# Norm rates behind the matmuls, B picked on TensorE, whole expert chunks, bf16 bias rows and a new order in a one-layer Perceiver block

### What is the reference?

```python
x = x + xattn(layernorm(x), ctx, mask)        # softmax(x ctx^T / 16, masked) ctx
x = x + mamba(layernorm(x), ...)
x = x + ffn(layernorm(x), ...)

def mamba(x):                                 # 512 channels, 16 states
    hidden, gate = split(x @ in_proj_w)
    u = silu(conv4(hidden) + conv_b)
    dt, Bm, Cm = rms of split(u @ x_proj_w, [128, 144])
    dt = softplus(dt @ dt_proj_w + dt_proj_b)
    s_t = exp(dt * A) * s_{t-1} + (dt * u) * Bm     # per channel and state
    y = sum_n(s_t * Cm) + u * D_param
    return (y * silu(gate)) @ out_proj_w

def ffn(x):                                   # every expert is 176 wide
    scores = softmax(x @ gate_w.T)            # 16 experts, top 6, renormalised
    out = sum_e combine[:, e] * ((silu(x @ g_e) * (x @ u_e)) @ w2_e)
    return out + shared swiglu (2 x 176 wide)
```

### What was edited?

- The rate of the first norm (with the 1/16 of attention) is applied as the scale of the softmax exponentials, and the rate of the third norm inside the router's exponential, the experts' tanh and their weights; before both matmuls only the mean is taken off.
- The router leaves out the division of its scores by their sum.
- For half 0, the first eight states of B are copied to all partitions by eight multiplies on TensorE; the other three quarters of B and C still go through DRAM, in another order.
- The two shared experts come first in the order of pairs. The columns of all pairs form one ring and are cut in whole chunks of 128: 25 chunks instead of 27 a half.
- The bias rows are split in three bf16 parts, stacked on 96 partitions, and added by one bf16 multiply.
- The keys are stored so that each load has one run of 4 KB a partition. Ten of 19 warm-up multiplies go.
- The calls are put in another order on TensorE, ScalarE, VectorE and GpSimd.

```diff
@@ norms, router, experts
+            def centre0(b):
+                dve.wait_ge(var_ready, b + 1)
+                v.tensor_scalar(xn_sb[:, b, :], x_sb[:, b, :], mv[:, b, 0, 0:1], None, ALU.subtract).then_inc(xn_ready, 1)
             def norm2(b):
-                ln_apply(2, b, x2_sb[:, b, :])
+                dve.wait_ge(xT_psum, B + b + 1)
+                dve.wait_ge(var_ready, 2 * B + b + 1)
+                v.tensor_scalar(xn_sb[:, b, :], x2_sb[:, b, :], mv[:, b, 2, 0:1], None, ALU.subtract).then_inc(xn_ready, 1)
...
-                                 bias=nma[:, :] if first else nm[:, b:b + 1], scale=SCALE, accum_out=sum4[:, b, j:j + 1]).then_inc(s["probs_ready"], 1)
+                                 bias=nma[:, :] if first else nm[:, b:b + 1], scale=rstd[:, b, 0:1], accum_out=sum4[:, b, j:j + 1]).then_inc(s["probs_ready"], 1)
...
-                    a.activation(tg[:, k % 4, :], gu_ps(k)[:, 0:I], ACT.Tanh, scale=0.5).then_inc(s["tg_ready"], 1)
+                    a.activation(tg[:, k % 4, :], gu_ps(k)[:, 0:I], ACT.Tanh, scale=half_rate[:, b:b + 1])\
+                        .then_inc(s["tg_ready"], 1)
...
-                v.reciprocal(exr[:, :], exs[:, :]).then_inc(s["exr_ready"], 1)
-                v.tensor_scalar(sc[:, 0:E], ex[:, :], exr[:, 0:1], None, ALU.mult).then_inc(s["sc_ready"], 1)
@@ TensorE: B, bias rows, chunks
+            def pick_B():
+                pe.wait_ge(s["bcT_ready"], 1)
+                pT_copied(pe, 0, KB // 2 - 1)
+                for n in range(NH):
+                    last = t_.matmul(in_ps[:, n * T:(n + 1) * T], ident[0:2 * N, n:n + 1].to_broadcast([2 * N, P]),
+                                     bcT[:, 0, :], start=True, stop=True)
+                last.then_inc(s["picked"], 1)
...
-                t_.matmul(z_ps(b).rearrange("p (c t) -> p c t", c=CT), rows_sb[:, 1, :], tile_rows, start=True, stop=False)
+                t_.matmul(z_ps(b).rearrange("p (c t) -> p c t", c=CT), row_parts[:, 1, :], tile_rows, start=True, stop=False)
...
-                for c, (lo, m) in enumerate(HC):
-                    last = t_.matmul(acc_ps[:, b * D:(b + 1) * D], hT[0:m, k % 2, c * P:(c + 1) * P],
-                                     w2_sb(p)[0:m, c, :], start=(p == 0 and c == 0),
-                                     stop=(p == PAIRS - 1 and c == 2))
+                for q, c in enumerate(CHUNKS[p]):
+                    m = chunk_rows(c)
+                    last = t_.matmul(acc_ps[:, b * D:(b + 1) * D], hT[0:m, k % 2, q * P:(q + 1) * P],
+                                     w2_sb(p)[0:m, q, :], start=(c == 0), stop=(c == ENDS[-1] - 1))
@@ TensorE: order of calls
             warm_up(9, ident[:, :], acc_ps)
-            warm_up(2, ident[:, :], acc_ps)
             mask_bias(0, 0)
+            xT(0, 0)
+            mask_bias(0, 2)
             mask_bias(0, 1)
-            xT(0, 0)
+            scores(0, 0)
             mask_bias(0, 3)
-            scores(0, 0)
-            mask_bias(0, 2)
             scores(0, 1)
-            warm_up(8, ident[:, :], acc_ps)
             scores(0, 2)
+            scores(0, 3)
             transposes(0, 0)
             transposes(0, 1)
-            scores(0, 3)
...
+            turn_bc(0)
             dt_bias(0)
-            turn_bc(0)
             dt_proj(0)
-            mask_bias(1, 3)
+            pick_B()
             mask_bias(1, 2)
             scores(1, 2)
+            mask_bias(1, 3)
             scores(1, 3)
...
             in_proj(1)
             conv(1)
+            gate_proj(1, 0)
+            gate_proj(1, 1)
+            x_proj(1)
             sum_states(3)
             sum_states(4)
-            gate_proj(1, 0)
-            x_proj(1)
             sum_states(5)
-            gate_proj(1, 1)
+            turn_dt(1)
             turn_y(0)
-            out_proj(0)
+            dt_proj(1)
+            turn_bc(1)
             sum_states(6)
             sum_states(7)
             turn_y(1)
-            turn_dt(1)
+            out_proj(0)
             out_proj(1)
-            dt_proj(1)
-            turn_bc(1)
             xT(2, 0)
             router(0)
...
```

More of the change, by code:

```diff
@@ L31, in build, with chunk_rows @@
     TOPK = 6
-    HC = [(0, P), (P, P), (2 * P, 2 * I - 2 * P)]
+    ENDS = [2 * I * (p + 1) // P for p in range(PAIRS)]
+    ENDS[-1] = -(-2 * I * PAIRS // P)
+    CHUNKS = [range(a, b) for a, b in zip([0] + ENDS, ENDS)]
+    RING = 4
+    FFN_LOADS = [16 * (3 if p == PAIRS - 1 else 2) for p in range(PAIRS)]
+    def chunk_rows(c):
+        return min(P, 2 * I * PAIRS - c * P)
     SCALE = float(D) ** -0.5
@@ L133, in build @@
         half_b = sb("half_b", [P, CT])
-        rows_sb = sb("rows_sb", [CT, 2, P])
-        half_ident = sb("half_ident", [CT, CT])
+        ROWS = 3 * 32
+        rows_sb = sb("rows_sb", [ROWS, 2, P])
+        row_parts = sb("row_parts", [ROWS, 2, P], BF16)
+        pick_some = sb("pick_some", [ROWS, CT])
+        pick = sb("pick", [ROWS, CT], BF16)
+        half_pick = sb("half_pick", [ROWS, CT], BF16)
         negA_sb = sb("negA_sb", [P, CT, N])
@@ L239, in build @@
         s = {}
-        for name in """zeroed ident_ready mask_ready ones_ready consts_ready
+        for name in """zeroed ident_ready mask_ready ones_ready consts_ready floor_ready
                 half_ready A_exp A_ready pads_ready dA0_ready
@@ L309, in _ @@
             load_ctx(0)
+            sp.dma_start(rows_sb[:, :, :], rows).then_inc(ld_rows, 16)
             sp.dma_start(x_sb[:, 1, :], x[1]).then_inc(ld_x[1], 16)
@@ L323, in load_w2 @@
             def load_w2(p):
[L324 to L327, removed]
+                first, n = CHUNKS[p][0], len(CHUNKS[p])
+                rest = chunk_rows(CHUNKS[p][-1])
+                whole = n if rest == P else n - 1
+                sp.dma_start(w2_sb(p)[:, 0:whole, :],
+                             w2[first * P:(first + whole) * P, :].rearrange("(c k) d -> k c d", k=P)).then_inc(ld_ffn[p], 16)
+                if whole < n:
+                    sp.dma_start(w2_sb(p)[0:rest, whole, :], w2[(first + whole) * P:, :]).then_inc(ld_ffn[p], 16)
             def spread_bc(b):
@@ L334, in spread_bc @@
                 sp.wait_ge(bc_saved, 16 * (b + 1))
-                for q in range(QUARTERS):
+                for q in range(QUARTERS) if b else (1, 2, 0, 3):
                     sp.dma_start(bc_sb[b][:, q * QUARTER:(q + 1) * QUARTER],
@@ L375, in rsqrt_var @@
                 pool.wait_ge(var_ready, B * l + b + 1)
-                g.tensor_scalar(ve[:, b, l:l + 1], mv[:, b, l, 1:2], LN_EPS, None, ALU.add).then_inc(ve_ready, 1)
+                if l == 0:
+                    g.tensor_scalar(ve[:, b, l:l + 1], mv[:, b, l, 1:2], LN_EPS, float(D), ALU.add,
+                                    ALU.mult).then_inc(ve_ready, 1)
+                else:
+                    g.tensor_scalar(ve[:, b, l:l + 1], mv[:, b, l, 1:2], LN_EPS, None, ALU.add).then_inc(ve_ready, 1)
                 pool.wait_ge(ve_ready, B * l + b + 1)
@@ L613, in hT_copy @@
                     act.wait_ge(s["w2_done"], k - 1)
[L614 to L619, removed]
+                n, rest = len(CHUNKS[p]), chunk_rows(CHUNKS[p][-1])
+                whole = n if rest == P else n - 1
+                last = a.copy(hT[:, k % 2, 0:whole * P], tr_ps[:, 0:whole * P])
+                if whole < n:
+                    last = a.copy(hT[0:rest, k % 2, whole * P:n * P], tr_ps[0:rest, whole * P:n * P])
+                last.then_inc(s["hT_ready"], 1)
             xT_copy(0, 0)
             softmax_exp(0, 0, 2)
+            softmax_exp(0, 2, 4)
             rescale()
-            softmax_exp(0, 2, 4)
             pT_copy(0, 2)
             pT_copy(0, 3)
-            decay_rates()
             xT_copy(0, 1)
@@ L646, in _ @@
             xT_copy(1, 1)
+            hpad_copy(1)
             decays(0, 3, 0)
-            hpad_copy(1)
             conv_tanh(1, 0)
-            decays(0, 3, 1)
             squares(1)
             gate_tanh(1)
+            decays(0, 3, 1)
             yT_copy(0)
-            yT_copy(1)
             softplus_exp(1)
             softplus_ln(1)
+            yT_copy(1)
+            decays(1, 0, 0)
             xT_copy(2, 0)
             gate_exp(0)
-            decays(1, 0, 0)
             ffn_tanh(0, 0, 0)
@@ L676, in _ @@
             decays(1, 2, 1)
+            hT_copy(0, 2)
+            hT_copy(0, 3)
             ffn_tanh(0, 5, 0)
             ffn_tanh(0, 5, 1)
-            hT_copy(0, 2)
-            hT_copy(0, 3)
             ffn_tanh(0, 6, 0)
+            ffn_tanh(0, 6, 1)
             decays(1, 3, 0)
+            ffn_tanh(0, 7, 0)
             decays(1, 3, 1)
+            ffn_tanh(0, 7, 1)
             hT_copy(0, 4)
             hT_copy(0, 5)
-            ffn_tanh(0, 6, 1)
-            ffn_tanh(0, 7, 0)
+            yT_copy(2)
             high(0)
+            ffn_tanh(0, 8, 0)
+            yT_copy(3)
+            hT_copy(0, 6)
             high(1)
[L690 to L694, removed]
             high(2)
@@ L697, in _ @@
```

(141 more changed lines are left out.)

244 lines of the change are left out of this document (136 added, 108 removed).

### What did one profiled run look like?

The page is one execution under the profiler, slowest core; times in us unless marked ns, Lnnn a source line. Parts: engine busy times, 40 slices in busy tenths (PEclk is TensorE's granted clock), DMA queues, the critical chain, the costliest instruction groups (busy, mean ns, idle before and its releaser), DMA issues.

```text
span 177.3 us, 2666 instructions
## 1 busy us (share of the span) xinstructions
PE 160.1 (90%) x836; PEld 123.9 (70%) x836; DVE 125.7 (71%) x231; ACT 100.8 (57%) x297; POOL 73.6 (42%) x57
## 2 busy tenths in 40 slices
PE   6999998999289979989479899999899998999994
PEld 6565865645087848956356577768787996899982
DVE  3234661854998999997679999999947883846530
ACT  2011601126999965540699988994665449675430
POOL 3200106060005757762102679995586264357100
PEclk9999999999969999999969999999999999999999
DMA  4999999601899999950094000000000001000000
GB/s 113 286 371 375 383 382 349 203 0 68 331 372 355 346 347 353 338 172 0 4 308 165 0 6 2 0 0 2 0 4 0 0 0 33 2 0 0 4 0 30
DMA packets 15979, 25.27 MB, mean 143 GB/s; under 512 B 1333, under 2 KB 10205, under 8 KB 15966
## 3 DMA queue, kind: packets, MB, share of 16 engines
q1 hardware_dynamic: 15966, 25.11, 42.0%
HBM read 24.81 MB, written 0.29 MB: 142 GB/s over the span
## 4 chain that ended last, share of the span: by engine, by line
PE 74%; ACT 12%; DVE 6%; POOL 3%; issue 3%; POOLq 0%; DVEq 0%; ACTq 0%
PE acc_ps L1468 13%; PE work L1443 11%; PE work L1438 10%; PE work L1386 6%; PE work L1258 5%; ACT dA L566 4%; PE acc_ps L1225 3%; PE tr_ps L1456 3%; PE work L1323 3%; DVE st L927 3%; PE work L1408 2%; POOL st L407 2%; PE work L1276 2%; PE tr_ps L1276 2%; PE acc_ps L1294 2%
## 5 line engine op out<-in xcount | busy, mean ns | idle before, releaser
L566 ACT ACTIVATE dA<-dt_sb,negA_sb 128x127 f32<-128x127 f32 x128 | 38.5, 398 | 0.0
L927 DVE TENSOR_TENSOR_SCAN st<-dA,work 128x1024 f32<-128x1024 f32 x16 | 36.5, 2282 | 1.1 <-ACT dA L566 0.4
L1468 PE MATMUL acc_ps<-big,ffn_buf 128*128 128x256 f32 (+1 forms) x108 | 25.8, 380 | 0.5 <-ACT ffn_buf L616 0.5
L407 POOL TENSOR_TENSOR st<-st,bc 128x1024 f32<-128x1024 f32 x7 | 16.5, 2359 | 20.8 <-DVE work L915 18.3
L1443 PE MATMUL work<-big,xT_sb 128*128 128x352 f32 x72 | 24.6, 487 | 0.0
L1468 PEld LDWEIGHTS acc_ps<-big,ffn_buf 128*128 128x128 f32 (+1 forms) x108 | 19.7, 190 | 3.2 <-ACT ffn_buf L616 1.1
L416 POOL TENSOR_TENSOR w_lo<-big,w_hi 128x704 fp32r<-128x704 f32 x9 | 17.3, 1928 | 10.0 <-PE work L1438 5.0
L407 POOL TENSOR_TENSOR st<-st,probs 128x1024 f32<-128x1024 f32 x7 | 16.5, 2363 | 6.7 <-ACT bc L586 3.9
L1443 PEld LDWEIGHTS work<-big,xT_sb 128*128 128x128 f32 x72 | 14.0, 203 | 6.6 <-issue 1.4
L991 DVE SCALAR_TENSOR_TENSOR ffn_buf<-ffn_buf,work 128x176 f32<-128x176 f32 x36 | 11.0, 330 | 9.9 <-ACT ffn_buf L581 9.1
L426 POOL TENSOR_TENSOR bc<-ffn_buf,bc 128x352 f32<-128x352 f32 x9 | 11.3, 1257 | 15.3 <-DVE ffn_buf L991 15.3
(11 more groups left out here) (162 smaller groups left out, 289.3 us busy)
## 6 DMA issues: line engine op xcount, KB each, us to landing
big<-in_w SPq DMA_DIRECT2D x9, 704.0 KB, 9.5
big<-in_ctx_t SPq DMA_DIRECT2D x8, 512.0 KB, 8.7
big<-in_ctx_n SPq DMA_DIRECT2D x4, 1024.0 KB, 12.9
big<-in_w SPq DMA_DIRECT2D x9, 256.0 KB, 9.4
bc<-bc_rows SPq DMA_DIRECT2D x4, 512.0 KB, 5.6
probs<-bc_rows SPq DMA_DIRECT2D x4, 512.0 KB, 5.2
inw_sb<-in_in_w SPq DMA_DIRECT2D x1, 1024.0 KB, 8.9
big<-in_w SPq DMA_DIRECT2D x9, 96.0 KB, 10.1
```

The costliest lines, as they stand in the source:

```text
L407: g.tensor_tensor(flat, flat, bc_sb[b][:, lo:lo + NH * T], ALU.mult).then_inc(s["mulC_done"], 1)
L566: last = a.activation(dA[:, m % 4, n, 1:T], dt_sb[:, b, i, 1:T], ACT.Exp, scale=negA_sb[:, i, nn:nn + 1])
L927: v.tensor_tensor_scan(st[:, m % 4].rearrange("p n t -> p (n t)"), dA[:, m % 4].rearrange("p n t -> p (n t)"), in_ps, 0.0, ALU.mult, ALU.a ...
L1468: last = t_.matmul(acc_ps[:, b * D:(b + 1) * D], hT[0:m, k % 2, c * P:(c + 1) * P], w2_sb(p)[0:m, c, :], start=(p == 0 and c == 0), stop=( ...
```

### How fast was the old version?

| what | value |
|---|---|
| median of 3 runs | 179.59 us |
| the profiled execution | 179.47 us, span 177.3 us |
| TensorE busy | 160.1 us (90%) |
| VectorE busy | 125.7 us (71%) |
| ScalarE busy | 100.8 us (57%) |
| GpSimd busy | 73.6 us (42%) |
| chain that ended last, on TensorE | 74% of the span |
| mean granted TensorE clock | 0.981 of full speed |

### Did it help?

Run time went down by 2.5%.

The changed kernel takes 175.01 us, the median of 6 executions, against 180.03 us before: ratio 0.975, 95% interval 0.9714 to 0.9786. In a second comparison the unaltered kernel took 174.77 us against 180.14.

A forecast was written before the change was run, and what follows sets the result against it. TensorE was taken as the bound, busy for 90% of the span and carrying 74% of the chain of waits. 2.2 + 1.6 + 1.5 + 2.5 - 1 = 6.8 us off 179.59 gave 172.8 us, range 168.8 to 177.0.

The forecast's parts named there:

- The opening: Start and first score blocks: ten of 19 warm-up multiplies go, eight of them between score blocks (1.78 us); 2.2 us counted.
- The bias rows: Float32 bias rows on TensorE become bf16: 0.4 + 0.7 us in the first half, half as much counted for the second; 1.6 us.
- Between the halves: Second half's step projection put ahead of two state sums and both output projections; second recurrence starts 1 to 2 us sooner: 1.5 us.
- The experts: Expert stages: 25 chunks a half for 27, four save some 2 us; shared experts first save about 0.5 us waiting: 2.5 us.
- the picks: Eight TensorE multiplies for B, two passes each: 1.8 us on TensorE, about 1 us of it felt as loss.
- The way to a slower kernel: First attention: without warm-ups the clock stays low, adding up to 12 us, ending near 185 us; chance of slower 0.07.

The follow-up runs named there:

- the unaltered kernel: The changed kernel with no further edit, run again for the trace of a quicker execution: 174.77 us against 180.14 us for the kernel before.

### Why was the prediction right in direction and about a third too large?

The forecast was 172.8 us, 6.8 us less than before; 5.0 us came off (180.0 to 175.0), inside the forecast range of 168.8 to 177.0. **The main cause of the gain is TensorE's work taken off two stretches where it is on the chain most of the time: 1.6 us between the first score block and the first scan, and 1.6 us after the last scan. The reordered middle gave 0.55 us net.** The largest piece of each was tested: the eight warm-up multiplies, put back alone, lengthened the first stretch by 1.78 us, and the two saved chunks, put back alone, the last one by 1.02 us. The stretches are read from two traces, the kernel before and a quick execution (174.91 us) of the changed kernel with two warm-up multiplies put back: 41.45 to 39.89 us in the first, 52.43 to 50.79 us in the last, and 76.24 to 75.69 us between the first and the sixteenth scan. That is 3.75 of the 4.2 us between the two spans; the other 0.45 is the start of the first score (7.18 and 6.73 us), which wandered between 6.3 and 7.8 us in all traces, of both kernels. The measured 5.0 has about 0.4 us more that lies outside the span (time less span is 2.2 us before and 1.8 after), and the execution traced before was 0.5 us below its median; what makes these is open. So little more than half of the 6.8 us is found in the stages that the forecast was made for, and that the total came nearer is in part luck. The longer executions of the changed kernel (177.1 to 178.1 us) gained only 2 to 3 us.

**The opening, forecast 2.2 us: mis-sized, 1.1 us by the readout.** The eight multiplies between the score blocks were on the chain, as said: put back alone into the changed kernel, they moved the first scan by 1.78 us. But in the kernel before, without them, the next step waits for the exponentials, and 1.08 us is what their removal alone gave up to the first scan; the changed kernel gained 1.11 us from the first score to the use of the readout's result (the probabilities times the values; 18.43 to 17.32), since what else changed there lost some 0.7 us, half of it in a wait of TensorE for VectorE's copy of the probabilities (0.35 us). What the two multiplies at the very start gave can't be told. With 22 records the warm-up took 4.07 to 4.96 us, with 18 it took 3.64 to 4.21, so its end does not go by the count alone: where 18 took 3.64 us the mask row behind them was already at the faster level (0.38 us for 512 columns), where they took 4.21 us it was not (0.60 us).

**The bias rows, forecast 1.6 us: about 0.7 us, of which 0.45 us was left at the first scan.** The step projection's row shrank from 1.05 to about 0.3 us on the chain. The convolution's row gave nothing (9.28 us before and 9.29 after, from the readout's result to the projection behind the convolution), since VectorE's share of the convolution ended last, as the quick execution's chain shows:

```profile
30.23 0.44 DVE hpad L890
30.69 0.60 DVE cg L901 x2
31.30 1.57 DVE cg L898 x6
32.87 0.34 DVE u_sb L912
```

The forecast had read TensorE's rows in this place and missed that VectorE was nearly as long beside them. From the readout's result to the first scan the kernel went from 23.02 to 22.57 us, with all that changed there: 0.4 us was lost again between the step projection and the scan (8.29 to 8.67 us). The rows of the second half fall under the scans and were not taken apart.

**Between the halves, forecast 1.5 us, 0.55 us measured: the step that failed is that an earlier step projection starts the second recurrence that much earlier.** VectorE began on the second half's first step sizes at 84.00 us instead of 89.58, 5.6 us sooner, 2.0 of them from the opening. But from the first scan to the eighth it took 31.69 us instead of 29.50: 1.7 us is the work that made it so, on VectorE ahead of the eighth scan (5.66 us after the seventh, 3.97 before), and 0.6 us lies ahead of the second scan, behind the longer exponentials told of below. From the eighth to the ninth it took 14.23 us instead of 17.32; there the routing and the first expert's products stand ahead of the scan's input on VectorE. Then 0.35 us was lost over the last eight scans. Of 3.1 us won here, 2.55 were paid.

**The experts, forecast 2.5 us: 1.6 us.** With 27 chunks put back alone the last stage grew by 1.02 us and the first half's by nothing: its experts run under scans that VectorE paces. The forecast counted all four chunks; two count. The other 0.6 us of the last stage is the new order, which was not taken apart: a wait of TensorE of 0.95 us is gone, and one of 1.30 us is new. It is for VectorE's rounding of the activations, 1.90 us in all five traces of the changed kernel and its variants, while GpSimd rounds weights beside it:

```profile
133.50 1.90 DVE L1068 TENSOR_TENSOR x_lo<-xT_sb,x_hi 128x256 fp32r<-128x256 f32 x1 [0.37 <-ACT x_hi L642]
133.45 1.68 POOL L449 TENSOR_TENSOR w_lo<-big,w_hi 128x704 fp32r<-128x704 f32 x1
```

Before, with GpSimd idle, the same operation took 0.41 us:

```profile
137.46 0.41 DVE L1007 TENSOR_TENSOR x_lo<-xT_sb,x_hi 128x256 fp32r<-128x256 f32 x1
```

That GpSimd's work beside it is the reason was not tested.

**Copying a quarter of B by eight multiplies (the picks), forecast 1 us lost: about 0.25 us.** They hold TensorE for 1.98 us, but the second half's exponentials could not start before ScalarE had made the first decays, and started 0.25 us after them. That is read from the trace; the picks were not taken out. What cost more was not in the sum: an exponential of 512 columns takes 771 to 779 ns with the rate as its scale, 672 to 684 before, and the block of four took 3.15 us on the chain instead of 2.66.

**The way to a slower kernel, 12 us by a low clock through the first attention, came in small.** In one traced execution of the changed kernel, and in one with 27 chunks, the first score block ran at the lower level, 3.38 us instead of 1.91 in the former, and the rest did not. A low granted clock came instead at the first expert multiplies, after TensorE had idled: 2.4 us in one execution of the changed kernel, nothing in the quick one. In the kernel before the same drop cost 0.4 us at most, as its removal with filler multiplies showed (179.6 against 180.0 us, not clear of noise), because VectorE's routing ended last. Lasting longer, it also ate the gain of the eight multiplies when they alone were taken out of the kernel before, together with a first score that started 0.65 us later: 180.5 us, no gain. So the parts do not add up one by one: the opening's gain reached the end only where the later order did not give it back to the clock.

### What carries over to other kernels?

Split two traces at the same few events (here the scans) before sizing anything: stages that repeat closely show at once which part of a change counts, and work taken from an engine counts only in the stages where that engine ends last. When something is taken off a chain, look at what is second there (VectorE's convolution, the exponentials, the routing), since the gain stops at it. And where an idle stretch of TensorE precedes a burst on the chain, one and the same kernel may have two times, as here (174.6 and 178.1 us).

### What did the runs show of the hardware?

- A scale read from a tile lengthens an activation by 90 to 100 ns: from 317 to 409 ns for 176 columns, and 672 to 684 before against 771 to 779 after for 512. The Trainium skill, "ScalarE: Activation LUTs", section "What ACT_TABLE_LOAD costs", gives about 93 ns for each operand of this kind; the trace agrees. Folding a rate into the activation is thus not free: 36 tanh cost ScalarE 3.3 us more.
- The granted clock in the rows was 1.00 over 6 to 12 us while records of 512 columns took 845 ns there and 446 later. At the opening the durations have to be read, not the clock row. The Trainium skill, "TensorE: Matmul & The Clock Gate", section "Seeing it yourself", warns that the clock events in traces can be unreliable; this case agrees for the opening, while at 90 to 94 us clock and durations went together.
- Thirteen multiplies that nothing reads, in 3 us of idle time, kept the granted clock at 1.00 at 90 to 94 us, where it had been 0.55 to 0.60 in the kernel before; the time hardly moved (179.57 against 180.00 us).
- The same subtraction of 128x256 on VectorE took 0.41 us with GpSimd idle and 1.90 us with a GpSimd operation of 1.68 us beside it; no run took the two apart.
